# Skip projection and part of the output projection moved into the scan, weights converted beside the feed-forward, 21 and 11 own tiles

## What was changed

`in_w`, `skip_w` and `out_w` are scaled and made bf16 in 48 pieces on VectorE during the feed-forward and stored; later stages load them ready. The own projection makes no skip. In the scan each unit makes its own skip product in steps 6 to 10 (16 matmuls) and its silu; in the second and later chunks 12 or 14 of the 16 units make a piece of the output (one tile of the chunk before by 512 columns, 16 matmuls). One PSUM bank takes both; the bank pair for delta and turned products shrinks to one bank used in two halves, and their steps move. The diagonals of B are built for a chunk at a time. The output projection is left with the last chunk's tiles. Own tiles are 21 and 11.

```diff
-N0 = 20
+N0 = 21
...
+    sym = di("sym", [N0, 128, ET, 128], BF16)
+    sinw = di("sinw", [ET, 128, D], BF16)
+    sskw = di("sskw", [ET, 128, D], BF16)
+    sow = di("sow", [ET, 128, D], BF16)
...
+        casts = [(src, dst, et) for et in range(ET)
+                 for src, dst in ((inwT, sinw), (skipwT, sskw), (outwT, sow))]
+        NW = len(casts)
+        casts_of = lambda u: range(u * NW // NU, (u + 1) * NW // NU)
...
+                def load_weight(pool, i):
+                    src, dst, et = casts[i]
+                    x = outwT[:, et, :].rearrange("p (a b) -> p a b", a=8) if dst is sow else (
+                        src[:, :, et * 128:(et + 1) * 128])
+                    pool.dma_start(out=wl[i % 2][:], in_=x).then_inc(g_ld[i % 2].up(16), 16)
+
+                def store_weight(pool, i):
+                    src, dst, et = casts[i]
+                    pool.wait_ge(g_w.sem, i + 1)
+                    pool.dma_start(out=dst[et], in_=wb[i % 2][:].rearrange("p a b -> p (a b)")).then_inc(
+                        g_st[i % 2].up(16), 16)
...
+                for u in range(NU + 1):
+                    if u < NU:
+                        for i in casts_of(u):
+                            store_weight(pool, i)
+                            if i + 2 < NW:
+                                load_weight(pool, i + 2)
+                    if u % 2 == 0 and u >= 4:
+                        store(pool, u // 2 - 2)
...
+                def weight(v, i):
+                    src, dst, et = casts[i]
+                    if i >= 2:
+                        v.wait_ge(g_st[i % 2].sem, 16 * (i // 2))
+                    v.wait_ge(g_ld[i % 2].sem, 16 * (i // 2 + 1))
+                    if dst is sow:
+                        v.tensor_copy(wb[i % 2][:], wl[i % 2][:]).then_inc(g_w.up())
+                    else:
+                        v.tensor_tensor(wb[i % 2][:], wl[i % 2][:],
+                                        normw_sb[:].unsqueeze(-1).broadcast_to((128, 8, 128)),
+                                        ALU.mult).then_inc(g_w.up())
...
+                    if u < NU:
+                        for i in casts_of(u):
+                            weight(v, i)
...
+        inw = sb(pre + "_inw", [128, ET, 8, 128], BF16)
...
-                            for m in range(NQ):
-                                project_half(pe, gi, et, m)
+                            project_half(pe, gi, et, 0)
+                            project_half(pe, gi, et, 1)
...
-                            for m in range(2, NQ):
-                                take(act, gi, et, m)
...
-                def piece(v, i):
-                    b = i // NW
-                    v.tensor_tensor(wts[i % NW][:, :, b * 256:(b + 1) * 256], tmpw[i % 2][:],
-                                    normw_sb[:].unsqueeze(-1).broadcast_to((128, 8, 256)),
-                                    ALU.mult)._wait_ge(c_w[i % 2].sem, 16 * (i // 2 + 1)).then_inc(c_wc.up())
-
-                for i in range(2 * NW):
-                    piece(v, i)
...
+        pieces = []
+        for w in range(ET, U):
+            nt, p = chunks[w // ET - 1][1] // 128, w % ET - 1
+            if 0 <= p < 2 * nt:
+                pieces.append((w, chunks[w // ET - 1][0] // 128 + p % nt, slice(p // nt * CH, (p // nt + 1) * CH)))
+        piece_at = {w: q for q, (w, tt, cs) in enumerate(pieces)}
...
+                def skip(pe, w, h, k0):
+
+                    if k0 == 0:
+                        if h == 1:
+                            pe.wait_ge(s_sk.sem, 3 * w + 1)
+                        else:
+                            pe.wait_ge(s_kw[w % 2].sem, 16 * (w // 2 + 1))
+                            if w % ET == 0:
+                                pe.wait_ge(s_xr.sem, 16 * (w // ET + 1))
+                            if w - 1 in piece_at:
+                                pe.wait_ge(o_sum.sem, piece_at[w - 1] + 1)
+                            elif w > 0:
+                                pe.wait_ge(s_sk.sem, 3 * w - 1)
+                    t0, nt = part(w, h)
+                    for kd in range(k0, k0 + 4):
+                        mi = pe.matmul(ps_o[:, 0:nt * 128], skw[w % 2][:, kd, :], xrc[:, t0:t0 + nt, kd, :],
+                                       start=(kd == 0), stop=(kd == 7))
+                    if k0 == 4:
+                        mi.then_inc(s_kp.up())
+
+                def output(pe, q, e0, e1):
+                    w, tt, cs = pieces[q]
+                    if e0 == 0:
+                        pe.wait_ge(s_sk.sem, 3 * w + 2)
+                        pe.wait_ge(o_ld.sem, 16 * (q + 1))
+                        if q == 0:
+                            pe.wait_ge(s_ow.sem, 16)
+                    for et in range(e0, e1):
+                        mi = pe.matmul(ps_o[:], ymt[:, et, :], oww[:, et, cs], start=(et == 0), stop=(et == ET - 1))
+                    if e1 == ET:
+                        mi.then_inc(o_pe.up())
...
+                    w, n = k // NS, k % NS
                     if k < U * NS:
-                        if k % NS == 2 and k // NS + 1 < U:
-                            low_delta(pe, k // NS + 1)
-                        if k % NS == 13 and k // NS + 1 < U:
-                            turned(pe, k // NS + 1)
-                        make_u(pe, k // NS, k % NS)
-                    if k >= 3:
-                        sum_y(pe, (k - 3) // NS, (k - 3) % NS)
+                        if w + 1 < U and n in (1, 4):
+                            low_delta(pe, w + 1, n // 4)
+                        if w + 1 < U and n in (12, 14):
+                            turned(pe, w + 1, n // 14)
+                        if n in (6, 7, 9, 10):
+                            skip(pe, w, n // 9, 4 * (n % 3 == 1))
+                        if w in piece_at and n in (11, 13, 15):
+                            output(pe, piece_at[w], *{11: (0, 5), 13: (5, 11), 15: (11, ET)}[n])
+                        make_u(pe, w, n)
+
+                    upto = k - 3
+                    if w > 0 and n in (3, 4):
+                        upto = w * NS - 1
+                    while summed <= upto:
+                        sum_y(pe, summed)
+                        summed += 1
...
+                def take_skip(act, w, h):
+                    if w > 0 and h == 0:
+                        act.wait_ge(s_ym.sem, 2 * w)
+                    t0, nt = part(w, h)
+                    act.activation(out=skt[:, t0 * 128:(t0 + nt) * 128], in_=ps_o[:, 0:nt * 128],
+                                   func=AF.Copy)._wait_ge(s_kp.sem, 2 * w + h + 1).then_inc(s_sk.up())
+
+                def silu(act, w):
+                    k = skt[:, 0:width(w)]
+                    act.activation(out=k, in_=k, func=AF.Silu)._wait_ge(s_sk.sem, 3 * w + 2).then_inc(s_sk.up())
...
+                    if n == 1 and w > 0:
+                        evict(act, w, 1)
+                    if n == 5 and w + 1 < U:
+                        grow(act, w + 1, 0)
+                    if n == 8 and w + 1 < U:
+                        grow(act, w + 1, 1)
+                        delta(act, w + 1)
+                    if n == 9:
+                        take_skip(act, w, 0)
+                    if n == 11 and w + 1 < U:
                         high(act, w + 1)
-                    if n == 14 and w + 1 < U:
-                        evict(act, w + 1)
+                    if n == 12:
+                        take_skip(act, w, 1)
+                    if n == 13:
+                        silu(act, w)
+                    if n == 15 and w + 1 < U:
+                        evict(act, w + 1, 0)
...
+                def diagonal(v, c, n):
+                    tb, nb = chunks[c][0] // 64, chunks[c][1] // 64
+                    v.tensor_tensor(Bd[:, 0:nb, n, :], eye2[:].unsqueeze(1).broadcast_to((128, nb, 64)),
+                                    bt[:, tb:tb + nb, n].unsqueeze(-1).broadcast_to((128, nb, 64)),
+                                    ALU.mult).then_inc(s_bd.up())
...
+                def add_residual(v, q):
+                    v.wait_ge(o_r[q % 2].sem, 16 * (q // 2 + 1))
+                    v.tensor_tensor(rp[q % 2][:], ps_o[:], rp[q % 2][:], ALU.add)._wait_ge(
+                        o_pe.sem, q + 1).then_inc(o_sum.up())
...
+                    if n == 0 and w - 1 in piece_at:
+                        add_residual(v, piece_at[w - 1])
...
+                    if n == NS - 1 and w % ET == ET - 1 and w + 1 < U:
+                        for m in range(NS):
+                            diagonal(v, w // ET + 1, m)
...
-                    if w + 1 < U and n == 7:
+                    if w + 1 < U and n == 5:
                         product(pool, w + 1)
-                    if w + 1 < U and n == 10:
+                    if w + 1 < U and n == 8:
...
+    def project_out(T0, NO, oww):
...
+                for i in range(NO - T0):
+                    pe.wait_ge(o_ld[i % 3].sem, 32 * (i // 3 + 1))
+                    if i >= 3:
```

(195 more changed lines are left out.)

285 lines of the change are left out of this document (118 added, 167 removed).

## What the kernel has to compute

```python
xn = layernorm(x)                                   # (4, 4096, 1024)
out = x + prb(xn) + ffn(xn)
def prb(resid):
    x = rmsnorm(resid) * norm_w
    skip = x @ skip_w.T                             # 1024 -> 2048
    x = silu(causal_conv4(x @ in_w.T))              # 1024 -> 2048
    delta = softplus(x @ wd1.T @ wd2.T + wd2_b)
    Bm, Cm = x @ wb.T, x @ wc.T                     # 16 states
    y = selective_scan(x, delta, Bm, Cm, -exp(A_log))
    y = (y + x * W_D) * silu(skip)
    return resid + y @ out_w.T                      # 2048 -> 1024
def ffn(x):                                         # blockwise FP4 quantize-dequantize ahead of each product
    return fp4_linear(silu(fp4_linear(x, w_gate)) * fp4_linear(x, w_up), w_down)   # 1024 -> 2816 -> 1024
```

## Baseline

| | us |
|---|---|
| time, median of 3 (3531.2 to 3540.79) | 3532.95 |
| the profiled execution | 3557.4 |
| its span on core 0 (even, the slowest) | 3555.3 |
| its span on core 1 (odd) | 3525.1 |

### Profiler output for the unedited kernel

The page is one execution under the profiler, slowest core; times in us unless marked ns, Lnnn a source line. Parts: engine busy times, 40 slices in busy tenths (PEclk is TensorE's granted clock), DMA queues, the critical chain, the costliest instruction groups (busy, mean ns, idle before and its releaser), DMA issues. The chain is left out here.

```text
span 3555.3 us, 54549 instructions; the slowest of 8 cores (3525.1 to 3555.3 us)
## 1 busy us (share of the span) xinstructions
PE 2271.5 (64%) x19788; PEld 1395.7 (39%) x20048; DVE 2711.1 (76%) x2328; ACT 1656.0 (47%) x2383; POOL 1986.7 (56%) x1272
## 2 busy tenths in 40 slices
PE   1222399999995887743556656566566665655287
PEld 1122255555552445632333333333333433333133
DVE  6888677776664554439999999999999999999611
ACT  6777522322221344333656555565556555555200
POOL 6899700000000111115989989899899899989400
PEclk9999999998886789976777676766777677777799
DMA  6566401011014432230010011110100210111265
GB/s 207 180 190 188 138 31 45 34 42 45 34 39 166 178 130 108 92 127 14 27 37 30 27 40 48 51 37 27 40 27 27 72 35 24 34 35 34 94 188 173
DMA packets 141466, 274.93 MB, mean 77 GB/s; under 512 B 52496, under 2 KB 81552, under 8 KB 141136
## 3 DMA queue, kind: packets, MB, share of 16 engines
q1 hardware_dynamic: 125584, 208.30, 18.6%
q0 software_dynamic: 15616, 63.09, 4.5%
HBM read 176.81 MB, written 94.54 MB: 76 GB/s over the span
## 5 line engine op out<-in xcount | busy, mean ns | idle before, releaser
L1350 DVE TENSOR_TENSOR_SCAN s_hb<-s_ab,h_sb,s_psu 128x896 f32<-128x896 f32 (+1 forms) x768 | 1466.8, 1971 | 95.1 <-PE s_psu L1236 89.7
L1387 POOL TENSOR_TENSOR s_hcb<-s_hb,s_Crep 128x896 bf16<-128x896 f32 (+1 forms) x768 | 1369.5, 1809 | 202.3 <-DVE s_hb L1350 192.5
L1236 PE MATMUL s_psu<-s_Bd,s_dxT 128*128 128x64 bf16 x10240 | 558.1, 218 | 345.8 <-DVE s_hb L1350 335.2
L1307 ACT ACTIVATE s_ab<-s_dt,A_sb 128x896 f32<-128x896 f32 (+1 forms) x768 | 751.0, 995 | 53.3 <-DVE s_hb L1350 50.9
L1236 PEld LDWEIGHTS s_psu<-s_Bd,s_dxT 128*128 128x128 bf16 x10240 | 501.9, 115 | 681.7 <-issue 671.6
L1246 PE MATMUL s_psy<-s_hcb,eye_sb 128*128 128x512 bf16 (+1 forms) x1329 | 489.4, 447 | 324.9 <-DVE s_ymb L1333 150.6
L537 POOL DMA_DIRECT2D racc<-f_r x20 | 10.9, 543 | 665.2 <-DVE f_r L652 665.2
L1313 ACT ACTIVATE h_sb<-s_hb 128x1 f32<-128x1 f32 x512 | 102.0, 199 | 362.1 <-DVE s_hb L1350 358.7
L598 ACT ACTIVATE f_h<-f_psg 128x384 f32<-128x384 f32 (+1 forms) x160 | 73.6, 460 | 418.4 <-PE f_psu L555 418.4
L390 PE MATMUL w_psc<-eye_sb,w_q 128*128 128x128 bf16 x688 | 87.9, 307 | 265.5 <-POOL w_q L328 265.3
L861 POOL DMA_DIRECT2D sxc<-c3o_xc x32 | 17.2, 539 | 406.4 <-ACT c3o_xc L792 406.4
(11 more groups left out here) (106 smaller groups left out, 3258.3 us busy)
## 6 DMA issues: line engine op xcount, KB each, us to landing
w_xl<-x_own SPq DMA_DIRECT2D x40, 512.0 KB, 5.0
s_xct<-sxc SPq DMA_DIRECT2D x32, 448.0 KB, 3.6
s_skt<-sskip SPq DMA_DIRECT2D x32, 448.0 KB, 4.3
sxc<-c3o_xc POOLq DMA_DIRECT2D x16, 768.0 KB, 3.7
sskip<-c3o_skb POOLq DMA_DIRECT2D x32, 384.0 KB, 4.5
w_x<-wg SPq DMA_DIRECT2D x22, 512.0 KB, 4.2
w_x<-wu SPq DMA_DIRECT2D x22, 512.0 KB, 4.5
racc<-w_r SPq DMA_DIRECT2D x20, 512.0 KB, 5.3
```

What stands on the lines that cost most here:

```text
L1236: mi = pe.matmul(ps_u[k % 2][:, tb * 64:(tb + 1) * 64], dxT[w % 2][:, tb, :], Bd[:, tb0 + tb, n, :], start=True, stop=True)
L1307: act.activation(out=ab[k % 4][:, 0:width(w)], in_=dtile[w % 2][:, 0:width(w)], func=AF.Exp, scale=A_sb[:, col:col + 1]).then_inc(s_a.up())
L1350: v.tensor_tensor_scan(hb[k % 4][:, 0:width(w)], ab[k % 4][:, 0:width(w)], ps_u[k % 2][:, 0:width(w)], h0_sb[:, col:col + 1], ALU.mult, AL ...
L1387: pool.tensor_tensor(hcb[k % 4][:, 0:wd], hb[k % 4][:, 0:wd], Crep[:, n, 0:wd], ALU.mult)._wait_ge(s_h.sem, k + 1).then_inc(s_hc.up())
```

## Measured

Change in run time: -2.7%.

The kernel after takes 3439.3 us (median of 4, 3437.8 to 3441.6), the kernel before 3532.1 beside it: ratio 0.9734, 95% interval 0.9716 to 0.9751. The forecast was 3300, with a range up to 3375: the sign was right and the size about 40% of the forecast.

What follows compares the result with a forecast made beforehand. The slowest core, one with own tokens alone, runs its stages in sequence, VectorE pacing the scan: 33 + 15 + 5 - 245 + 88 - 130 = -234 us takes 3533 to about 3300 us, between 3245 and 3375.

Steps and rivals of the forecast that it cites:

- Waits for the new TensorE and ScalarE work: 15: Scan: waits caused by the work newly put on TensorE and ScalarE, put at 15 us.
- the scan's +88 us: Scan: 48 wide units +47, residual additions 19, diagonals 37, start 30 shorter, waits 15; together +88 us.
- the rival of the prediction: Scan: TensorE at its lower clock becomes the limit, units 48 and 40 us, kernel about 3690; slower given 0.04.
- forecast +48: Feed-forward: one tile more costs 33 us and the 48 weight conversions on VectorE 15 us.
- -245: Own projection: half its matmuls and the delaying weight conversion go; 21 tiles take 245 us, a change of -245 us.
- -130: Output: 205 us for 20 tiles becomes 75 us for 7 tiles with start and end, a change of -130 us.
- the conversions, put at 15 us: Feed-forward: 48 weight conversions on VectorE, just ahead of the product TensorE's third block waits for, cost 15 us.
- near 3250: Whole kernel: the cores other than core 0's kind, with a tile less, were put near 3250 us.
- A unit of 36.5 us: Scan: each of 48 wide units takes 36.5 us, against 37 for a wide unit before.
- The 2 us that a unit lost once before: Scan: each unit before lost about 2 us to turning on TensorE; GpSimd's two products now start two steps earlier.
- The even cores did become the slowest, as forecast: Whole kernel: cores with own tokens alone, core 0's kind, become slowest, since they get a tile more.

## Review

### Why the prediction named the right side and the wrong size

**The main cause of the outcome.** The change gains 93 us (3532 to 3439, ratio 0.973). On an even core it saves 230 us by taking the skip product and the weight conversions out of the own projection and 161 us at the output, and pays 212 us in the scan and 84 in the feed-forward and norms, all with a tile more. More than half of the scan's price is not work but a wait: ScalarE copies the carried state of the step two back behind each factor (exp(delta A)) that it makes, which holds it to a lead of two steps over VectorE; the skip evictions, the silu and its two table loads (3.55 us at a stretch) do not fit into that lead, and units of the two chunks whose state is carried take 40.8 us instead of 37. With the copy one step later and nothing else changed the kernel took 3327.6 us, 112 us less; its scan stage took 1855 us instead of 1969, and those units 37.0 and 37.5 us.

**The step that failed** is the term "Waits for the new TensorE and ScalarE work: 15" of the scan's +88 us. The scan took +212, 124 more, and making the copy one step later takes back 114 of that: this wait is what the term had too small. The prediction gave no reason for the 15 and did not ask how far ahead of VectorE ScalarE may run. The trace before showed that its lead is bounded by the state copy (first row; the second is the kernel after with the copy one step later):

```profile
L1313 ACT ACTIVATE h_sb<-s_hb 128x1 f32<-128x1 f32 x512 | 102.0, 199 | 362.1 <-DVE s_hb L1350 358.7
...
L1495 ACT ACTIVATE h_sb<-s_hb 128x1 f32<-128x1 f32 x512 | 101.3, 198 | 315.5 <-DVE s_hb L1547 312.8
```

Ahead of the copy ScalarE sat idle until a scan step ended, for 362 us in all. That row alone does not give the price, since with the copy one step later it still has 315 us and VectorE hardly waits for ScalarE any more (9 us in all, 62 with the copy two steps back): what counts is the step that the copy waits for, two back or three, and whether the other work on ScalarE fits into that lead.

**ScalarE full, or silu alone, is not it.** With the silu replaced by a copy, so that no table is loaded, the kernel took 3394.9 us: 44 of the 112 us. With the state copy one step later the table loads stay and VectorE waits 2.5 us in all for ScalarE's factors. And the same later copy in the kernel before changed nothing (3536.5 us, ratio 0.9987): it takes the short lead and the new work together.

The Trainium skill, "ScalarE: Activation LUTs", section "What ACT_TABLE_LOAD costs", gives 1283 ns for the load and a drain of about 1380 ns with each switch. The trace has the 1283 ns, 96 times, and no such drain: load, silu and load follow one another with 0.01 to 0.02 us between them, and by the page's figure two switches would have taken 5.3 us, not 2.6. The measurement decides.

**TensorE as the limit, the rival of the prediction, did not come.** It supposed the clock to stay low under up to 32 more matmuls in a unit, and the kernel to take 3690 us. Even cores had a mean granted clock of 0.82 to 0.83 before and 0.87 to 0.88 after; with most of the new matmuls left out it was 0.84, and the kernel took 3433 us, 6 less. With the new matmuls the granted clock was higher, and they cost next to nothing.

**The other terms** came out less close than their sum: feed-forward +77 us (forecast +48), own projection -230 (-245, where 488 less 245 would have been -243), output -161 (-130). That these misses nearly cancel is luck. The lengths after the change were forecast well (own projection 245, measured 247; output 75, measured 67); the lengths before were read off core 0 in windows of 25 us, and came out up to 24 us from the means of cores 2, 4 and 6 (own projection 488 and not 477, output 205 and not 228). In the feed-forward the place of the price was right and its size was not: the conversions, put at 15 us, stand ahead of the product, and TensorE's gate matmuls wait 45 us for VectorE on an even core, 1 us before; with 32 us for a tile more these are the 77. Core 0 alone would show +45 and seem to confirm the +48, but only because its clock was low before the change. On the odd cores the conversions weigh more, since 22 half tiles carry the same 48 pieces: 64 us of such waits on core 1, and their feed-forward got longer (391 to 443 us) with a tile less. That is part of why they ended at 3345 us and not near 3250.

**A unit of 36.5 us** was 0.5 too low: with the state copy one step later a unit takes 37.0 us, and 37.5 with a residual addition. The 2 us that a unit lost once before are still mostly lost: VectorE then waits 80 us in the 48 units for u, the scan's input from TensorE (90 before).

**The split.** The even cores did become the slowest, as forecast. With 20 and 12 tiles the change took 3399.8 us, the odd cores last at 3399, so 21 and 11 cost 40 us as the change stands. With the state copy one step later 21 and 11 ends nearly level (3322 and 3289 us on cores 0 and 1); 20 and 12 was not tried there.

### What to carry to other kernels

Before new work goes onto an engine that looks half idle, see what ends its idle time: if it waits for the pacing engine step after step, its slack is the lead its waits allow, in steps, and not its idle share. Count for each instruction on it which step it must wait for; the one that waits for the youngest step sets the lead, however small it is (here a copy of one column, 0.2 us, took one of the three steps that four buffers allow). Then place the tiles of work between cores by the spans that result: here 20 and 12 was 40 us better beside the wait, and without the wait 21 and 11 ended nearly level.

### What the hardware showed that was not expected

Cores with the same work need not get the same clock. In the feed-forward before the change, core 0's granted clock was 1.00 (the upper level, 2.4 GHz) up to 840 us and 0.81, between the two levels of 1.2 and 2.4 GHz, from 841 us to the stage's end; cores 2, 4 and 6 of the same execution kept 1.00, and so did core 0 when the kernel before ran with its state copy one step later, an edit that touches only the scan (there core 4 fell to 0.81 instead, for good by 975 us). Before the change core 0's TensorE was busy 23.8 to 25.0 us of each 25 us window from 450 to 1025 us, theirs 23.9 to 25.0, so how busy it was does not tell them apart; the cause stays open. The fall made core 0's feed-forward 34 us longer than theirs. After the change the clock of core 0 was 1.00 in all windows but one (0.93) up to 1125 us, with TensorE busy 21 to 24 us of 25. Before a stage of one core is taken as the basis of a forecast, its clock is to be set beside that of the other cores.
